# A four-layer graph network: one-hots before the first sort, record gathers in layer_0, the second sort in pieces in hop_1 with half of the sweep

## The chip, the cores and the metric

One core of one Trainium2 chip. The metric is device time in microseconds (us): 5082.21 for the kernel before, median of 3 runs (5076.52 to 5084.85). Engines: PE (TensorE), DVE (VectorE), ACT (ScalarE), POOL (GpSimd), SP (SyncE).

## The reference, cut to what matters

```python
x = layernorm(x + segment_sum(w * (x @ W0)[dst], src, N) + b0)     # layer 0
# layer 1: self loops added, two hops, D^-1/2 A D^-1/2, then W1, b1
for _ in range(2):
    h = zeros.at[row].add(edge_weight * h[col])
x = layernorm(x + h @ W1.T + b1)
# layer 2: m = [x[dst], x[src]] @ W_pre.T + b_pre; max, min, mean, std of m
# by dst, times 1, log-degree and its inverse; W_post, W_lin
x = layernorm(x + (concat(x, scaled) @ W_post.T + b_post) @ W_lin.T + b_lin)
# layer 3: mean of x[src] by dst
x = layernorm(x + relu(mean @ W_l.T + b + x @ W_r.T))
```

N = 100000 rows of 128 floats, 25000 edges (src, dst, weight).

## The kernel before, in words

A row without edges needs no other row. **The sweep** (dense, from L738) computes all four layers for all 100000 rows in 196 steps of 512 columns, 49 steps in each of layer_0, hop_1, hop_2 and layer_2, and stores them to out. In a step, pe_first (L809 to L812) centres and projects, pe_var0 (L816), pe_second (L820, L822) and pe_rows (L828, L830) follow; between them stand squares and roots on ACT and dve_first (L876), dve_second (L882), dve_third (L894, L899) on VectorE. sq, spread, z1 and z2 have one buffer each.

**The edge part** computes the rows that have edges, in 49 steps of 512 slots of the sorted edge list, and writes its rows over those of the sweep. A step is four tiles of 128: GpSimd gathers four or eight times 128 rows by an indirect DMA (L172; onto what is there, L177) or scatters them (L182), TensorE turns the tiles, and a scan on VectorE sums them along the list (L1420, L1630, L1848, L2051), with a row of 0 and 1 (keep_row) that ends each segment. Its six blocks end at a barrier each:

- prepare (L212): SP copies x_wide into nodes; a bitonic sort of 32768 keys on VectorE sorts the edges by src (sort(0), from L589, exchanges L612 and L613; TensorE turns the list, L506 and L511); GpSimd gathers the 196 tiles of edge records (first_recs) by the sorted ids; one-hots (L687) and their matmuls (L539, eight a tile over 196 tiles) count degrees; a scan (L693) and look-ups make aux, which SP writes into nodes in pieces of 16 bytes (L352); sort(1) sorts by dst.
- layer_0 (L980): per step 8 gathers (xd, xs); w_row comes from a list w_line.
- hop_1 (L1269): GpSimd gathers onto own rows of u (4 per step), and per step 4 record tiles (taken_recs, L172) by the second sort's ids.
- hop_2 (L1430): 4 accumulating gathers (vd) a step, W1, the norms and the layer-2 rows y1, z and y3 of the source slots. At its start inv_n_line is written in pieces of 4 bytes (L1511), ahead of the first load.
- layer_2 (L1679): 8 gathers (y1d, zs); messages, extremes, sums, projections.
- layer_3 (L1912): 12 transfers: gather y2s, scatter_src (rows y3 of the source slots into out), scatter_dst.

**Order.** Each engine runs a list written by hand: stepped(steps, [(lag, stage), ...]) calls at every place each stage for step place − lag, in the order of the table. Buffers (4, in layer_3 8) and semaphores couple the engines; GpSimd waits in layer_0 for the projection of step j − 3, in layer_2 for the message of j − 3.

## Time and profile before

| | |
|---|---|
| median of 3 runs | 5082.21 us |
| profiled execution | 5080.48 us, span 5078.8 us |
| PE busy | 3362.4 us (66%) |
| DVE busy | 3051.4 us (60%) |
| ACT busy | 2117.4 us (42%) |
| POOL busy | 2405.7 us (47%) |
| granted PE clock, mean | 0.82 |

The table sums over blocks of different limits, so no share says what bounds the kernel; read it block by block. Busy POOL time is the issuing of DMAs, and the 0.3 us between two of them is not counted.

### The profile page before, as it was taken

The numbers are of one execution on the slowest core, as the hardware profiler recorded it, in microseconds if no ns is written. First come the engines' busy times: TensorE is split into PE (matmuls) and PEld (weight loads), VectorE is DVE, ScalarE is ACT, GpSimd is POOL, SyncE is SP. The second block draws the span as 40 slices with busy tenths as digits, with TensorE's granted clock in tenths as the row PEclk, the third lists the DMA queues.
The fourth block names the chain that finished last, engine by engine and source line by source line (L and its number), as shares of the span: only waits on it lengthen the run. The fifth ranks groups of instructions, "written<-read, shape, count | busy, mean of one in ns | idle before, by whom it ended". The sixth has DMA issues, their size and how long they took to land. (4 is left out here: it accounts for less than half of the span.)

```text
span 5078.8 us, 57367 instructions
## 1 busy us (share of the span) xinstructions
PE 3362.4 (66%) x14088; PEld 2021.5 (40%) x14088; DVE 3051.4 (60%) x11638; ACT 2117.4 (42%) x6647; POOL 2405.7 (47%) x2180
## 2 busy tenths in 40 slices
PE   3119428888875677628888884999999993333323
PEld 2007313444432333315555553555555552222222
DVE  7008838999994444427777774777777772212223
ACT  0000006777773454426666663455555551111111
POOL 2760024555525888833333333333333306666665
PEclk6559759999997988868888887999999995555555
DMA  9433695666656555596666663343433423223321
GB/s 325 111 2 2 6 50 164 188 184 185 185 168 121 125 126 126 121 73 147 161 150 155 153 153 100 103 115 113 113 113 113 112 73 107 79 76 88 89 77 50
DMA packets 901836, 597.19 MB, mean 118 GB/s; under 512 B 243579, under 2 KB 797363, under 8 KB 900606
## 3 DMA queue, kind: packets, MB, share of 16 engines
q1 hardware_dynamic: 788606, 481.97, 40.3%
q0 software_dynamic: 112896, 111.55, 10.7%
q8 instruction: 115, 1.88, 0.1%
q14 instruction: 219, 1.79, 0.1%
HBM read 377.97 MB, written 274.49 MB: 128 GB/s over the span
## 5 line engine op out<-in xcount | busy, mean ns | idle before, releaser
L177 POOL DMA_INDIRECT vd<-v_all,hop_id x196 | 302.9, 1546 | 540.2 <-DMA vd<-v_all 494.2
L172 POOL DMA_INDIRECT xd<-nodes,first_recs x196 | 196.5, 1003 | 643.8 <-POOLq L200 355.2
L172 POOL DMA_INDIRECT y1d<-y_all,own_id x196 | 196.0, 1000 | 590.0 <-PE bank L1767 462.4
L539 PE MATMUL double<-onehot 128*98 128x256 f16 x1568 | 209.2, 289 | 248.9 <-issue 170.0
L809 PE MATMUL double<-xt,center 128*128 128x512 f32 x392 | 231.4, 675 | 207.4 <-DMA xt<-in_x_turned_dram 163.5
L687 DVE TENSOR_SCALAR onehot<-count,digit 128x256 f16<-128x256 f16 (+1 forms) x784 | 179.9, 302 | 276.5 <-remote 220.3
L177 POOL DMA_INDIRECT ud<-u_all,hop_id x196 | 304.2, 1552 | 87.7 <-issue 59.4
L836 ACT ACTIVATE sq<-double,b_c_col 128x512 f32<-128x512 f32 x196 | 132.1, 674 | 498.8 <-PE double L812 275.1
L869 ACT ACTIVATE d_rows<-z,d_shift,d_rstd 128x128 f32<-128x128 f32 x784 | 320.9, 481 | 3.2 <-DVE d_shift L925 2.8
L2051 DVE TENSOR_TENSOR_SCAN agg<-keep_row,agg,bank 128x512 f32<-128x512 f32 x49 | 62.7, 1279 | 401.8 <-DMA out_dram<-d_rows 327.7
L876 DVE SCALAR_TENSOR_TENSOR z<-spread,b_c_col,double 128x512 f32<-128x512 f32 x196 | 144.0, 735 | 256.7 <-ACT spread L841 199.7
L855 ACT ACTIVATE squares<-double 128x128 f32<-128x128 f32 x784 | 205.7, 277 | 196.0 <-PE double L830 88.1
L539 PEld LDWEIGHTS double<-onehot 128*98 128x98 f16 x1568 | 174.0, 131 | 284.7 <-issue 174.5
L882 DVE SCALAR_TENSOR_TENSOR z<-spread,b_c_col,double 128x512 f32<-128x512 f32 x196 | 145.0, 740 | 231.4 <-ACT spread L849 222.8
L172 POOL DMA_INDIRECT y2s<-y_all,y_id x196 | 198.9, 1015 | 177.1 <-POOLq L200 117.7
L816 PE MATMUL double<-sq,mean_of 128*128 128x512 f32 x392 | 237.4, 690 | 60.0 <-ACT sq L836 38.3
L820 PE MATMUL double<-z,two_c 128*128 128x512 f32 x392 | 215.2, 631 | 82.9 <-DVE z L876 44.2
L182 POOL DMA_INDIRECT out_dram<-y_out,dst_rows_id x196 | 192.8, 984 | 162.4 <-ACT y_out L972 106.9
L972 ACT ACTIVATE y_out<-pre,y_shift_sb,y_rstd_sb 128x128 f32<-128x128 f32 x588 | 241.7, 483 | 50.0 <-DVE y_shift_sb L966 34.4
L172 POOL DMA_INDIRECT first_recs<-in_edges_dram,first_id x196 | 196.3, 1002 | 117.5 <-issue 59.4
L172 POOL DMA_INDIRECT zs<-z_slots,z_id x196 | 208.0, 1061 | 60.0 <-issue 60.0
L172 POOL DMA_INDIRECT xs<-nodes,first_recs x196 | 202.9, 1035 | 60.0 <-issue 58.5
(381 smaller groups left out, 9625.8 us busy)
## 6 DMA issues: line engine op xcount, KB each, us to landing
nodes<-in_x_wide_dram SPq DMA_DIRECT2D x8, 6468.0 KB
xt<-in_x_turned_dram SPq DMA_DIRECT2D x196, 256.0 KB, 3.1
keep_row<-keep_line SPq DMA_DIRECT2D x196, 256.0 KB
out_dram<-d_rows SPq DMA_DIRECT2D x196, 256.0 KB, 3.3
y_all<-y_out SPq DMA_DIRECT2D x147, 256.0 KB
w_row<-w_line SPq DMA_DIRECT2D x49, 256.0 KB
u_all<-u_out SPq DMA_DIRECT2D x49, 256.0 KB
u_all<-loc_u_out SPq DMA_DIRECT2D x49, 256.0 KB
```

What stands on the lines that cost most here:

```text
L172: return pool.indirect_dma_start(out=to, out_offset=None, in_=table, in_offset=bass.IndirectOffsetOnAxis(ap=idx, axis=0), bounds_check=bou ...
L177: return pool.indirect_dma_start(out=to, out_offset=None, in_=table, in_offset=bass.IndirectOffsetOnAxis(ap=idx, axis=0), compute_op=ALU.a ...
L182: return pool.indirect_dma_start(out=table, out_offset=bass.IndirectOffsetOnAxis(ap=idx, axis=0), in_=rows, in_offset=None, bounds_check=b ...
L539: mm = pe.matmul(double[q][0:HI_ROWS, c * LO:(c + 1) * LO], onehot[:, side, at:at + HI_ROWS], lo, start=False, stop=True, skip_group_check ...
L687: last = dve.tensor_scalar(onehot[:, t % 2, AT[n]:AT[n] + WIDTHS[n]], count16[:, 0:WIDTHS[n]], digit[:, n, t:t + 1], None, ALU.is_equal)
L809: pe.matmul(a, center[:], xt[:, j % 3], start=True, stop=True)
L816: pe.matmul(a, mean_of[:], sq[:], start=True, stop=True).then_inc(var0, 1)
L820: pe.matmul(b, two_c[:], z1[:], start=True, stop=True)
L855: last = act.activation(squares[:, t], rows2[:, t], ACT.Square, accum_out=q2[:, j % 2, t:t + 1])
L869: last = act.activation(d_rows[:, j % 4, t], z3[:, j % 2, t], ACT.Identity, scale=d_rstd[:, j % 2, t:t + 1], bias=d_shift[:, j % 2, t:t + 1])
L882: dve.scalar_tensor_tensor(out=z2[:], in0=spread[:], scalar=b2_c_col[:], in1=b, op0=ALU.mult, op1=ALU.add).then_inc(made2, 1)
L972: last = act.activation(to[:, t], rows[:, t], ACT.Identity, scale=ln.rstd_sb[:, j % 2, t:t + 1], bias=ln.shift_sb[:, j % 2, t:t + 1])
```

## The change

prepare: one-hots come first, then the first sort; neither record gathers, w_line nor the second sort are left in it. layer_0: POOL gathers the records too, 12 indirect DMAs a step; SP writes 512 weights of w_line a step and loads one place later. dense: two buffers for sq, spread, z1, z2, four for xt, banks as an argument, two more semaphores. hop_1: 98 dense steps; edge stages at every second place; the second sort in 64 pieces; no record gathers. hop_2: record gathers ahead of the accumulating ones; inv_n_line at the end, turned on PE; its lists and logarithm too. layer_2: no dense part, scatter_src moved in from layer_3, so 12 transfers a step (layer_3: 8), TensorE's banks doubled. Tables of all engines are reordered. The diff, cut:

```diff
+def one_in(n, which, stage, j):
+    if j % n == which:
+        stage(j // n)
...
+def parts_of_sort(most):
+    parts = []
+    for merge in range(1, ID_BITS + 1):
+        sides = ((COLUMNS, merge),) if merge <= 8 else ((ACROSS, merge - 8), (REST, 8))
+        for side, bits in sides:
+            parts += [(side, merge, falling(top, max(top - most + 1, 0))) for top in range(bits - 1, -1, -most)]
+    return parts
+SORT_PARTS = parts_of_sort(2)
+IDS_AT = 1 + len(SORT_PARTS)
+FLAGS_AT = IDS_AT + 2
...
+            def exchange(dve, bit, done):
+                dve.wait_ge(sorted_to, done)
+                a = sorting[done % 2][:].rearrange("p (g u r) -> p g u r", u=2, r=1 << bit)
+                to = sorting[(done + 1) % 2][:].rearrange("p (g u r) -> p g u r", u=2, r=1 << bit)
+                dve.tensor_tensor(to[:, :, 0, :], a[:, :, 0, :], a[:, :, 1, :], ALU.min)
+                dve.tensor_tensor(to[:, :, 1, :], a[:, :, 0, :], a[:, :, 1, :], ALU.max).then_inc(sorted_to, 1)
...
-                for n in range(4):
-                    sp.wait_ge(recs_in[n], 16 * TILES // 4)
-                sp.dma_start(w_line.bitcast(I32).rearrange("(t p a) -> p t a", p=P, a=1), first_recs[:, :, 2:3],
-                             allow_slow_non_contiguous=True).then_inc(lines_out, 16)
...
-                pool.wait_ge(ids_ready[0], 1)
-                for t in range(TILES):
-                    gather(pool, first_recs[:, t, :], edges, first_id[:, t:t + 1], recs_in[t % 4], bound)
...
-                sort(1, tile_id)
...
+                s0.start(dve, key_in, place_id)
+                for merge in range(1, 9):
+                    s0.merge_columns(dve, merge, falling(merge - 1))
+                for merge in range(9, ID_BITS + 1):
+                    s0.merge_rows(dve, merge, falling(merge - 9))
+                    s0.merge_rest(dve, merge, falling(7))
+                s0.ids(dve, first_id)
+                s0.flag_ends(dve, False)
+                s0.take_ends(dve, ends[0])
...
+        def dense(sem, room, start, steps, banks):
...
+            of_var0, of_p1, of_var1, of_p2, rows2, rows3 = banks
+            rows2, rows3 = four(rows2), four(rows3)
+            var_free = root1 if of_var0 is of_var1 else root0
+            p1_free = made2 if of_p1 is of_p2 else made1
...
+                    wait(pe, loaded[j % 4], 16 * (j // 4 + 1))
+                    wait(pe, var_free, j)
+                    pe.matmul(of_var0, center[:], xt[:, j % 4], start=True, stop=True).then_inc(centred0, 1)
+                    wait(pe, p1_free, j)
+                    pe.matmul(of_p1, one_c, xt[:, j % 4], start=True, stop=False)
+                    pe.matmul(of_p1, bias3[:, B_ONE:B_ONE + D], ones3[:], start=False, stop=True).then_inc(first, 1)
...
                 def act_sq0(act, j):
-                    wait(act, first, j + 1)
-                    wait(act, var1, j)
-                    act.activation(sq[:], a, ACT.Square, bias=b0_c_col[:]).then_inc(sq0, 1)
+                    wait(act, centred0, j + 1)
+                    wait(act, var0, j - 1)
+                    act.activation(sq0_sb[:, j % 2], of_var0, ACT.Square, bias=b0_c_col[:]).then_inc(sq0, 1)
...
+        single = [double[0][:, 0:512], double[0][:, 512:1024], double[1][:, 0:512], double[1][:, 512:1024]]
+        shared = (single[0], single[1], single[0], single[1], single[2], single[3])
...
-                for j in range(NSTEP):
+                bound_recs = pool.to_reg(SLOTS - 1)
+                def gather_recs(j):
+                    for t in range(T):
+                        tile = T * j + t
+                        gather(pool, first_recs[:, tile, :], edges, first_id[:, tile:tile + 1], recs_in[j % 4], bound_recs)
+                def gather_x(j):
                     side = j % 4
+                    wait(pool, recs_in[side], 64 * (j // 4 + 1))
                     wait(pool, projected, j - 3)
                     wait(pool, aux_kept, j - 3)
                     for t in range(T):
                         tile = T * j + t
                         gather(pool, xd[:, side, t], nodes, first_recs[:, tile, 1:2], gathered[side], bound)
                         gather(pool, xs[:, side, t], nodes, first_recs[:, tile, 0:1], gathered[side], bound)
+                stepped(NSTEP, [(0, gather_recs), (2, gather_x)])
...
+                def write_w(j):
+                    wait(sp, recs_in[j % 4], 64 * (j // 4 + 1))
+                    sp.dma_start(w_line[j * STEP:(j + 1) * STEP].bitcast(I32).rearrange("(t p a) -> p t a", p=P, a=1),
+                                 first_recs[:, T * j:T * (j + 1), 2:3], allow_slow_non_contiguous=True)\
+                        .then_inc(line_out[j % 4], 16)
                 def load(j):
+                    wait(sp, line_out[j % 4], 16 * (j // 4 + 1))
...
-                    (1, load), (0, partial(dn.load, sp)), (5, store), (5, partial(dn.store, sp)), (6, store_y1)])
+                    (0, write_w), (2, load), (1, partial(dn.load, sp)), (6, store), (6, partial(dn.store, sp)), (7, store_y1)])
...
+            dn = dense(sem, room, NSTEP, 2 * NSTEP,
+                       (bank[2][:], single[0], single[1], single[0], single[2], single[3]))
+            s1 = sorter(sem, bank[3][:, 0:COLS], bank[3][:, COLS:2 * COLS])
...
-                stepped(NSTEP, [(0, gather_u), (3, gather_recs)])
-                for t in range(T):
-                    pool.wait_ge(recs_in[t], 16 * NSTEP)
+                stepped(NSTEP, [(0, gather_u)])
...
+                def store_lines(j):
+                    if j == FLAGS_AT + 1:
+                        sp.wait_ge(s1.flags, 3)
+                        for line, what in ((keep_line[1], keep_all), (low_line, low_all), (high_line, high_all)):
+                            sp.dma_start(line.rearrange("(p c) -> p c", p=P), what[:]).then_inc(lines_out, 16)
...
+                def sort_turns(j):
+                    if 1 <= j < IDS_AT:
+                        side, merge, bits = SORT_PARTS[j - 1]
+                        if side == ACROSS and merge - 9 in bits:
+                            s1.turn_in(pe, merge)
+                        if side == REST and 7 in bits:
+                            s1.turn_out(pe, merge)
+                    if j == IDS_AT:
+                        s1.turn_ids(pe)
...
+                def sort_part(j):
+                    if j == 0:
+                        dve.wait_ge(keys_set, 1)
+                        s1.start(dve, sort_in, tile_id)
+                    if 1 <= j < IDS_AT:
+                        side, merge, bits = SORT_PARTS[j - 1]
+                        if side == COLUMNS:
+                            s1.merge_columns(dve, merge, bits)
+                        if side == ACROSS:
+                            s1.merge_rows(dve, merge, bits)
+                        if side == REST:
+                            s1.merge_rest(dve, merge, bits)
...
+                    (1, partial(dn.dve_stats, dve)), (0, sort_part), (2, partial(one_in, 2, 0, scan))])
...
+                stepped(NSTEP, [(0, gather_recs), (0, gather_v)])
...
-                sp.dma_start(inv_n_line.rearrange("(t p a) -> p t a", p=P, a=1),
-                             inv_n[:].rearrange("p (t a) -> p t a", a=1), allow_slow_non_contiguous=True)\
-                    .then_inc(line_out, 16)
...
+                sp.wait_ge(line_copied, 1)
+                for n in range(2):
+                    sp.dma_start(inv_n_line[n * HALF_LIST:(n + 1) * HALF_LIST].rearrange("(t p) -> t p", p=P),
+                                 line_rows[0:TILES // 2, n, :]).then_inc(line_out, 16)
...
+                pe.wait_ge(inverse, 1)
+                pe.wait_ge(z_made, NSTEP)
+                for n in range(2):
+                    some = slice(n * (TILES // 2), (n + 1) * (TILES // 2))
+                    mm = pe.transpose(bank[0][0:TILES // 2, n * P:(n + 1) * P], inv_n[:, some], ident[:])
+                mm.then_inc(line_turned, 1)
...
+                def scatter_src(j):
+                    wait(pool, src_rows_in[j % 4], 16 * (j // 4 + 1))
+                    for t in range(T):
+                        tile = T * j + t
+                        scatter(pool, out, src_rows_id[:, tile:tile + 1], src_rows[:, j % 4, t], src_scattered[j % 4],
+                                bound_out)
+                stepped(NSTEP, [(0, gather_both), (2, scatter_src)])
...
+                def load_src_rows(j):
+                    wait(sp, src_scattered[j % 4], 64 * (j // 4))
+                    sp.dma_start(src_rows[:, j % 4], by_slot(y3_slots, j)).then_inc(src_rows_in[j % 4], 16)
                 stepped(NSTEP, [
-                    (5, partial(dn.store, sp)), (5, store), (0, load), (0, partial(dn.load, sp))])
-                dn.all_stored(sp)
+                    (1, load_src_rows), (5, store), (0, load)])
...
-                    wait(pe, messages_out, 2 * j)
-                    pe.matmul(bank[0][:], w_dst_t, own_turned[:, j % 2], start=True, stop=True)
...
-                stepped(NSTEP, [(0, gather_y2), (1, scatter_src), (5, scatter_dst)])
+                stepped(NSTEP, [(0, gather_y2), (5, scatter_dst)])
```

GpSimd in layer_0, two steps after the start; before, pairs of gathers only:

```order
L172 DMA xd<-nodes,first_recs 128x132
L172 DMA xs<-nodes,first_recs 128x132
L172 DMA xd<-nodes,first_recs 128x132
L172 DMA xs<-nodes,first_recs 128x132
L172 DMA xd<-nodes,first_recs 128x132
```

and now:

```order
L223 DMA first_recs<-in_edges_dram,first_id 128x4 x4
L223 DMA xd<-nodes,first_recs 128x132
L223 DMA xs<-nodes,first_recs 128x132
L223 DMA xd<-nodes,first_recs 128x132
L223 DMA xs<-nodes,first_recs 128x132
```

Four record gathers stand ahead of each step's eight.

TensorE in hop_1 (L1353 turns ud, L1360 turns agg back); before, from one turn to the next:

```order
L1353 MATMUL bank<-ident,ud 128x128 x4
L809 MATMUL double<-xt,center 128x512
L811 MATMUL double<-xt,made_w 128x512
L812 MATMUL double<-ones,bias 128x512
L1360 MATMUL bank<-ident,agg 128x128 x4
L816 MATMUL double<-sq,mean_of 128x512
```

and now, where L1434 and L1441 are those turns and L337 turns the list of the second sort:

```order
L1441 MATMUL bank<-ident,agg 128x128 x4
L859 MATMUL bank<-xt,center 128x512
L861 MATMUL double<-xt,made_w 128x512
L862 MATMUL double<-ones,bias 128x512
L866 MATMUL bank<-sq_sb,mean_of 128x512
L880 MATMUL double<-ident,z_16843 128x128 x4
L883 MATMUL double<-made_w,z_16843 128x128 x4
L337 MATMUL bank<-ident,sorting 128x128 x2
L871 MATMUL double<-z_16842,two_c 128x512
L874 MATMUL double<-sq_sb,mean_of 128x512
L1434 MATMUL bank<-ident,ud 128x128 x4
```

pe_var0 (L866) now follows pe_first (L859 to L862) at the same place, where it had lag 1, and the sort's turn stands between two dense stages.

## Rows read from the trace of the kernel before

**Rows 1.** Windows of the six blocks: PE, PEld, DVE, ACT, POOL busy (count), PEclk, DMA, GB/s
```profile
0.00:712.00 712.00, 253.95 (x1740) 200.56 (x1740) 359.04 (x1410) 12.33 (x29) 207.82 (x219) 0.65 0.65 81
712.00:1533.00 821.00, 648.63 (x2450) 312.13 (x2450) 718.84 (x3334) 545.78 (x1911) 399.71 (x393) 0.96 0.61 174
1533.00:2191.00 658.00, 436.30 (x1519) 217.84 (x1519) 300.35 (x1002) 309.90 (x1079) 503.33 (x392) 0.87 0.57 120
2191.00:3106.00 915.00, 688.43 (x3185) 449.32 (x3185) 659.15 (x2900) 571.01 (x1718) 302.93 (x196) 0.84 0.65 141
3106.00:4198.00 1092.00, 1037.57 (x3969) 617.54 (x3969) 788.47 (x2210) 534.01 (x1568) 404.03 (x392) 0.98 0.38 107
4198.00:5078.80 880.80, 297.48 (x1225) 224.06 (x1225) 225.52 (x785) 144.39 (x343) 587.90 (x588) 0.56 0.29 81
```

**Rows 2.** Windows of shorter stretches, same columns
```profile
200.00:300.00 100.00, 8.70 (x37) 6.74 (x38) 4.99 (x20) 0.00 (x0) 76.73 (x77) 0.50 0.05 2
400.00:500.00 100.00, 92.31 (x758) 77.56 (x756) 86.24 (x381) 0.00 (x0) 0.00 (x0) 1.00 0.08 1
812.00:1437.00 625.00, 524.09 (x1998) 253.16 (x1999) 585.44 (x2719) 444.74 (x1559) 324.59 (x320) 0.99 0.66 186
1600.00:2100.00 500.00, 353.50 (x1234) 175.94 (x1232) 240.58 (x807) 251.78 (x880) 404.33 (x315) 0.89 0.56 126
3300.00:4100.00 800.00, 800.00 (x3093) 478.60 (x3092) 611.67 (x1724) 414.34 (x1219) 309.56 (x301) 1.00 0.40 114
```

**Rows 3.** GpSimd's groups from 1600 to 2100 us, in hop_1
```profile
L177 POOL DMA_INDIRECT ud<-u_all,hop_id x158 | 245.2, 1552 | 48.1 <-issue 48.1
L172 POOL DMA_INDIRECT taken_recs<-second_recs,second_id x157 | 159.7, 1017 | 47.8 <-issue 47.8
```

**Rows 4.** Timeline of TensorE in layer_3
```profile
4635.19 0.37 PE L2016 MATMUL double<-turned_w,agg 128*128 128x128 f32 x1 [2.42 <-issue]
...
4650.55 2.08 PE L2008 MATMUL double<-turned_w,own_turned 128*128 128x128 f32 x8
```

**Rows 5.** Scans of VectorE in stretches: duration, first and last start
```profile
L2051 DVE TENSOR_TENSOR_SCAN agg<-keep_row,agg,bank x28: 1278/1279/1280, 4499.5 to 4981.8; 128x512 f32<-128x512 f32 x28
...
L1848 DVE TENSOR_TENSOR_SCAN agg<-rows,agg,msg x38: 1284/1284/1284, 3319.1 to 4094.3; 128x512 f32<-128x512 f32 x38
```

**Rows 6.** Timeline of preparation
```profile
8.18 0.29 DVE L589 TENSOR_SCALAR centred<-key_in 128x256 f32<-128x256 int32 x1
...
34.21 0.59 PE L499 MATMUL bank<-b_alone_col,center 128*128 128x1 f32 x2
...
105.76 0.52 DVE L687 TENSOR_SCALAR onehot<-count,digit 128x256 f16<-128x256 f16 x2
...
563.34 2.29 DVE L693 TENSOR_TENSOR_SCAN inclusive<-chunks,double 98x1024 f32<-98x1024 f32 x1 [1.17 <-PE double L539]
...
582.79 0.95 SPq L352 DMA_DIRECT2D nodes<-aux  x1
```

**Rows 7.** SyncE's queue at the start of hop_2
```profile
2194.53 46.15 SPq L1489 DMA_DIRECT2D vd<-v_all  x1
```

**Rows 8.** Scans of hop_1 before its record gathers begin
```profile
L1420 DVE TENSOR_TENSOR_SCAN agg<-keep_row,agg,bank x5: 1255/1264/1266, 1584.5 to 1619.6; 128x512 f32<-128x512 f32 x5
```

**Rows 9.** VectorE's groups from 583 to 676 us, the second sort
```profile
L612 DVE TENSOR_TENSOR sorting<-sorting 128x128 f32<-128x128 f32 x120 | 35.1, 292 | 4.2
```

**Rows 10.** Scans of three whole blocks: count, first and last start
```profile
L1420 DVE TENSOR_TENSOR_SCAN agg<-keep_row,agg,bank x49: 1252/1265/1281, 1573.4 to 2165.8; 128x512 f32<-128x512 f32 x49
...
L1630 DVE TENSOR_TENSOR_SCAN agg<-keep_row,agg,bank x49: 1278/1279/1281, 2257.8 to 3078.3; 128x512 f32<-128x512 f32 x49
...
L2051 DVE TENSOR_TENSOR_SCAN agg<-keep_row,agg,bank x49: 1278/1279/1281, 4210.9 to 5041.8; 128x512 f32<-128x512 f32 x49
```

**Rows 11.** Timeline of TensorE in hop_2, two places
```profile
2644.63 1.13 PE L816 MATMUL double<-sq,mean_of 128*128 128x512 f32 x2
...
2677.92 2.00 PE L816 MATMUL double<-sq,mean_of 128*128 128x512 f32 x2
```

609 lines of the change are left out of this document (311 added, 298 removed).

## The prediction, made before the changed kernel ran

> **What bounds the kernel now.** I read the windows of the six blocks first [rows 1]. Each block ends at a barrier, so their times add, and each has a limit of its own. In preparation no engine is busy for much over half of the 712 us; GpSimd's 207.82 us of gathers are the first thing to look at. In layer_0 the busiest is VectorE (718.84 of 821 us), in hop_1 GpSimd (503.33 of 658), in layer_2 TensorE (1037.57 of 1092, and 800.00 of 800 in its middle [rows 2]), in layer_3 GpSimd (587.90 of 880.80). In hop_2 nothing is above 76%.
>
> Then GpSimd's groups [rows 3]: a plain gather takes 1017 ns and 0.30 us of issue (47.8 us over 157), together 1.32 us; an accumulating one 1552 ns and 0.30, together 1.85 us. GpSimd does nothing else, so its floor per step is a count: 4 × 1.85 + 4 × 1.32 = 12.7 us in hop_1.
>
> Then what a stream of gathers does to TensorE. From 200 to 300 us GpSimd issued 77 of them without a pause, and TensorE completed 37 instructions in 100 us; from 400 to 500, with no gathers, 758 [rows 2]. Layer_3 shows it in one place [rows 4]: while GpSimd streams, a single matmul of 0.37 us at 4635.19 stands behind 2.42 us of idle time in which TensorE waits for nothing that the trace shows ("issue"); at 4650.55 the stream has paused and eight go in 2.08 us. I call this starving. It ends itself, since consumers that fall behind make GpSimd wait: layer_3 issues 12 transfers a step, 12 × 1.31 = 15.7 us, and its scans in the middle come every 17.9 us (27 intervals of 482.3 us) [rows 5]. The other 2.2 us are GpSimd's pauses.
>
> **Preparation, 712 to 390 us.** The timeline [rows 6] reads as a chain: first sort 8.18 to about 105; one-hots from 105.76 to 563.34; then 19.4 us to the write of aux into nodes at 582.79, which with what follows it runs to the block's end, 129 us. One-hots need neither sort nor gathers, and start instead when TensorE has prepared the weights at 34.5 us. 94.75 tiles are counted in the 100 us without gathers (758 matmuls at 8 a tile), 1.055 us each: 196 take 207 us, where 458 are spent now; the gathers that starve them are gone. Sum: 34.5 + 207 + 19.4 + 129 = 390. The first sort now runs beneath the write of aux (97.5 us in 129). Its cover matters: were that write shorter than 98 us, the sort would set the end. **That the second sort leaves costs and saves nothing here**: today it is the one beneath the write. Named for the second sort, this part's gain is in fact the gathers' and the first sort's.
>
> **layer_0, 821 to 1004.** GpSimd now issues 12 plain transfers per step, 15.7 us, beside VectorE's 15.6 us (320 transfers, so 40 steps, in 625 us [rows 2]). Two limits of one height, and now without the pauses that GpSimd has today (8 transfers, 10.5 us of 15.6). The pauses come back as stalls: layer_3's 2.2 us is the nearest row, but TensorE issues 2450 / 49 = 50 instructions a step here and 25 there [rows 1], so I take 3.0: pace 18.7. Bounds: 15.7, if nothing is starved, and 15.7 + 15.6 = 31, if nothing overlaps. 48 × (18.7 − 15.6) = 149; twelve gathers that stand ahead of the first rows, 16; stores one place deeper, one step, 19. The per-step write of 512 four-byte weights stands on SP ahead of loads and stores: the like write of 25088 held SP's queue for 46.15 us [rows 7], 0.94 us for a forty-ninth, at most 2 if it repeats a fixed start; SP has room. Of what waits behind it (load, lag 2; stores) nothing is due within a step. 821 + 149 + 16 + 19 = 1005, say 1004.
>
> **hop_1, 658 to 924.** It now holds 98 dense steps. GpSimd's part falls to 4 × 1.85 = 7.4 us per two places and stops binding. The dense loop's own pace is the question. Before the record gathers begin, hop_1 already runs a dense step in 8.8 us (35.1 us over four intervals [rows 8]), so 97 × 8.8 = 854. Double buffers can shorten that; the sort pieces lengthen it. An exchange is two instructions of 0.29 us [rows 9], a place holds at most two exchanges and a sign or copy, 1.6 us of VectorE; VectorE has 240.58 us busy in 500 [rows 2], 6.1 us per 12.7, so one dense step, half a scan and a sort piece make about 7. TensorE: 353.50 in 500, 9.0 us per step with its turns, nearer 7.7 with half of them. Both lie under 8.8 by little; bounds 7.7 and 10.5. Start 40.4 us and tail 25.2 as now [rows 10], list writes 5: 924. A late sort piece is behind nothing but the next dense_first on VectorE, and its turn on TensorE sits between two dense stages; each can add a wait.
>
> **hop_2, 915 to 808.** The accumulate loop's first load is issued at 2194.53 but held 46.15 us behind the 4-byte write of inv_n_line (L1511) [rows 7]; that write leaves the start: −46. At the end two transposes, a copy, rows of 512 bytes, the lists and the logarithm add 16. Pace now 17.1 us (820.5 over 48 [rows 10]); GpSimd with the record gathers needs 12.7 of it, and below 15 TensorE and VectorE stand (688.43 and 659.15 over 49 steps, 14.0 and 13.5). Whole stretches run with the same matmuls at half speed: two L816 matmuls take 1.13 us at one place and 2.00 at another [rows 11], TensorE's clock at its 2.4 and 1.2 GHz levels (granted 0.84 over the block). I take 15.5 for the reordered tables, bounds 14.0 and 18.2: 48 × 1.6 = −77. 915 − 46 + 16 − 77 = 808.
>
> **layer_2, 1092 to 1021.** Pace 20.95 us, TensorE without a gap (775.2 over 37 [rows 5]). The dense part is worth 6 to 7 us of it (hop_1's 9.0 us a step less eight transposes, some 1.3 us, is 7.7 at 0.89 of the clock [rows 2]), so TensorE keeps 14 to 15. But GpSimd goes from 8 to 12 transfers: 16.0 us, again continuous, and SP loads src_rows ahead of them. As in layer_0 I add about 3: 19.2. 48 × (19.2 − 20.95) = −84, one step more of lag +13. Bounds 16.0 and 31.
>
> The Trainium skill has a rule that speaks against this part (Perfetto Trace Analysis, Matmul Optimizations): "The matmul engine dynamically scales power based on utilization", so matmuls should stand back to back. By that rule alone, at the lower level (2.00 for 1.13 us [rows 11]) 14.5 us would become 25.7, and the sum 4803 + 48 × 6.5 = 5115. The trace agrees in direction, 1.00 granted in the middle of layer_2 now and 0.56 in layer_3 [rows 1, 2]; a stage with 14.5 us of matmuls in 19.2 lies between them.
>
> **layer_3, 881 to 655.** 8 transfers instead of 12: 10.4 + 2.2 = 12.6 us where the mean is 17.3 (830.9 over 48 [rows 10]): 48 × −4.7 = −226.
>
> **Sum:** 390 + 1004 + 924 + 808 + 1021 + 655 = 4802, with 1.7 us around the span (5080.48 against 5078.8) **4803**. The profiled run is 1.7 us under the median of 5082.21, so nothing is corrected. In short: 322 us gained in preparation and 226 in layer_3, much of it handed back in layer_0 and hop_1.
>
> **Rivals.** *A, no starving outside preparation:* pauses in bursts of 12 suffice, as those between today's bursts of 8 do. Then layer_0 855, layer_2 872, layer_3 549: 4803 − 149 − 149 − 106 = **4400**. For it: with bursts of 8 layer_0's TensorE gets through 1998 matmuls in 625 us and keeps VectorE's 15.6 us [rows 2]. Against it: layer_3 does, with 12. The Trainium skill (SBUF — State Buffer, "SBUF: two separate sides") says that only the port shared by VectorE and GpSimd contends and "PE, ACT, and DVE's dedicated pair never wait on anyone"; by that rule A would hold everywhere; the 37 against 758 instructions speak against it.
>
> *B, slower:* in layer_0 and layer_2 a full GpSimd queue starves TensorE before it starves itself, so bursts and catching up alternate, one step in two. Pace 23 in both, halfway between 15.7 and 31: 48 × (4.3 + 3.8) = +388, **5190**. It turns the sign from about 22 us in both.
>
> *C, hop_1's dense chain:* sort pieces and a lower clock (0.87 there today [rows 1]) make a step 10.5 us: 97 × 1.7 = +165, **4968**. The shared bank of p1 and p2 speaks for it.
>
> *D, it does not do what it says:* the second sort was hidden, so its move is worth 0; that is in the sum already.
>
> **Chances.** Forecast 0.52, A 0.17, C 0.18, no change 0.02 (partial sums of B and the others meeting at 5082; 0.2%, 10 us, is about what a measurement can tell), B 0.11. Faster 0.87, same 0.02, slower 0.11. Range: A's 4400 with a little room below to 5080, which holds forecast, A, C, and leaves B out.
>
> **What would show it.** Preparation at 390 with about 760 matmuls per 100 us from 40 us on; scans of layer_0 18 to 19 us apart with single matmuls behind idle time by "issue" in between; hop_1's steps 8.8; first vd gather of hop_2 46 us earlier; layer_2's TensorE below 0.9 busy; layer_3 12.6 a step. Wrong is the forecast if layer_0 keeps 15.7 (A) or reaches 22 (B).

## The result and the profile after

The changed kernel takes 4623.51 us (median of 8 runs, 4597.29 to 4636.79) where the kernel before takes 5082.19 (median of 8 runs beside it); the ratio is 0.9095 (95% interval 0.9073 to 0.9116), 459 us less. The forecast was 4803 with a range of 4390 to 5080: inside the range, 180 us under the forecast, which had 279 us of gain.

The windows of the six blocks of the changed kernel (columns as in [rows 1]):

```profile
0.00:395.60 395.60, 225.35 (x1704) 181.36 (x1704) 285.00 (x1127) 12.32 (x29) 11.20 (x23) 0.80 0.92 144
395.60:1494.30 1098.70, 757.15 (x2450) 371.92 (x2450) 707.22 (x3333) 544.88 (x1911) 622.26 (x588) 0.83 0.71 131
1494.30:2282.90 788.60, 717.46 (x2682) 346.56 (x2682) 608.61 (x2215) 566.86 (x1960) 304.48 (x197) 0.97 0.57 133
2282.90:3046.50 763.60, 602.40 (x3187) 387.95 (x3187) 650.76 (x2900) 573.53 (x1718) 505.84 (x392) 0.97 0.69 171
3046.50:4013.60 967.10, 778.46 (x2842) 477.88 (x2842) 549.81 (x1278) 276.02 (x687) 684.12 (x588) 0.90 0.43 116
4013.60:4623.80 610.20, 276.22 (x1225) 214.49 (x1225) 225.46 (x785) 143.85 (x343) 393.76 (x392) 0.61 0.29 81
```

Against the forecast (us):

| block | before | forecast | measured | off by |
|---|---|---|---|---|
| preparation | 712 | 390 | 395.6 | +6 |
| layer_0 | 821 | 1004 | 1098.7 | +95 |
| hop_1 | 658 | 924 | 788.6 | −135 |
| hop_2 | 915 | 808 | 763.6 | −44 |
| layer_2 | 1092 | 1021 | 967.1 | −54 |
| layer_3 | 881 | 655 | 610.2 | −45 |

The first and last start of each block's scan, which answer to [rows 5, 10]:

```profile
L1260 DVE TENSOR_TENSOR_SCAN agg<-keep_row,agg,msg x49: 1269/1275/1308, 441.9 to 1467.9; 128x512 f32<-128x512 f32 x49
...
L1538 DVE TENSOR_TENSOR_SCAN agg<-keep_row,agg,bank x49: 1261/1272/1275, 1551.0 to 2273.3; 128x512 f32<-128x512 f32 x49
...
L1758 DVE TENSOR_TENSOR_SCAN agg<-keep_row,agg,bank x49: 1278/1280/1281, 2299.2 to 3015.9; 128x512 f32<-128x512 f32 x49
...
L2000 DVE TENSOR_TENSOR_SCAN agg<-rows,agg,msg x49: 1282/1284/1320, 3076.3 to 3980.9; 128x512 f32<-128x512 f32 x49
...
L2187 DVE TENSOR_TENSOR_SCAN agg<-keep_row,agg,bank x49: 1278/1280/1281, 4026.8 to 4586.1; 128x512 f32<-128x512 f32 x49
```

Divided by 48 intervals, a step takes 21.4 us in layer_0 (forecast 18.7). The forecast set that against the 15.6 of a middle stretch; over the whole block the kernel before took 16.2, from this line:

```profile
L1182 DVE TENSOR_TENSOR_SCAN agg<-keep_row,agg,msg x49: 1270/1272/1284, 726.7 to 1503.9; 128x512 f32<-128x512 f32 x49
```

A step takes 15.05 in hop_1, which is 7.52 for a dense step (8.8), 14.9 in hop_2 (15.5), 18.85 in layer_2 (19.2) and 11.65 in layer_3 (12.6).

Preparation went as drawn. The timeline, answering to [rows 6], has the scan of the counts at 246.19 (563.34 before) and the write of aux at 265.66, with the first sort starting at 265.40 beneath it and its last copies at 355.92:

```profile
246.19 2.29 DVE L729 TENSOR_TENSOR_SCAN inclusive<-chunks,double 98x1024 f32<-98x1024 f32 x1 [1.17 <-PE double L657]
...
265.40 0.29 DVE L317 TENSOR_SCALAR centred<-key_in 128x256 f32<-128x256 int32 x1
...
265.66 92.85 SPq L505 DMA_DIRECT2D nodes<-aux  x4
358.56 32.04 SPq L509 DMA_DIRECT2D keep_line<-keep_all  x1
...
355.92 0.43 DVE L397 COPY ends<-bank 128x98 f32<-128x98 f32 x2 [0.78 <-PE bank L364]
```

In hop_2 the first load is issued at 2282.98 and no longer held ([rows 7] 46.15 us); the first scan comes 16.3 us after the block's start, 66.8 before.

**GpSimd's pauses in layer_0 stayed.** The forecast had a stream without them. Of GpSimd's waits, before from 812 to 1437 us, now from 600 to 1400:

```profile
POOL xd L172 <- PE bank L1116: 215.1, 40, 7.0
POOL xd L223 <- issue: 226.2, 150, 10.9
```

Before, 8 transfers (10.5 us) are followed by a pause of 5.4 us. Now 12 transfers (16.5 us) are followed by one of 5.1: of the 226.2 us, 38 pauses make up 192, the others are the usual 0.3 between two transfers. Burst and pause stand one behind the other, so four more transfers lengthen the step by their own time.

**Layer_2 has a shape that its mean hides.** Two stretches of its scan, nine scans each, that share three scans: 125.4 us for eight intervals in the first, 15.7 each, and 164.1, 20.5 each, in the second:

```profile
L2000 DVE TENSOR_TENSOR_SCAN agg<-rows,agg,msg x9: 1282/1284/1285, 3433.8 to 3559.2; 128x512 f32<-128x512 f32 x9
...
L2000 DVE TENSOR_TENSOR_SCAN agg<-rows,agg,msg x9: 1282/1284/1284, 3526.0 to 3690.1; 128x512 f32<-128x512 f32 x9
```

Most intervals are 15.4; three times in the block there is one of 43 to 45 beside some of 16 to 24, and among the first four are 35.5 and 27.6. Windows of TensorE and GpSimd inside a good stretch and inside one of the stalls:

```profile
3200.00:3320.00 120.00, 114.71 (x433) 71.23 (x434) 81.16 (x190) 42.51 (x108) 95.93 (x80) 0.97 0.53 139
3366.00:3396.00 30.00, 2.67 (x10) 1.26 (x9) 3.49 (x14) 1.06 (x3) 22.14 (x23) 0.61 0.35 89
```

GpSimd issues without a pause in both; TensorE is 114.71 of 120 us busy in the first and 2.67 of 30 in the second. The timeline of the stall, TensorE, then ScalarE, then GpSimd:

```profile
3368.58 0.60 PE L1916 MATMUL bank<-ident,y1d 128*128 128x128 f32 x4
3397.45 1.22 PE L1922 MATMUL bank<-own_turned,turned_w 128*128 128x512 f32 x1 [28.27 <-ACT own_turned L1952]
```

```profile
3396.81 0.58 ACT L1952 COPY own_turned<-bank 128x512 f32<-128x512 f32 x1 [24.56 <-DMA z_slots<-z_out]
```

```profile
3393.87 0.98 POOL L233 DMA_INDIRECT out_dram<-src_rows,src_rows_id  x1 [0.30 <-issue]
3401.51 1.04 POOL L223 DMA_INDIRECT y1d<-y_all,own_id  x1 [6.66 <-PE bank L1924]
```

TensorE's turn ends at 3369.2, and ScalarE's copy, which waits for it and for nothing later, starts 27.6 us afterwards, 2 us after GpSimd's last issue. The releaser that the trace names for ScalarE (a DMA of the block before) cannot be one. Either TensorE's semaphore reached ScalarE late or ScalarE itself was held; the trace does not tell these apart. The end of the stream is not needed for it: in e10 below VectorE starts as late while GpSimd goes on issuing.

GpSimd is slow there itself. In layer_2 its gathers are no longer 1.00 and 1.06 us:

```profile
L233 POOL DMA_INDIRECT out_dram<-src_rows,src_rows_id x183 | 214.7, 1173 | 87.3 <-issue 54.6 <-DMA src_rows<-y_slots 32.6
L223 POOL DMA_INDIRECT y1d<-y_all,own_id x180 | 209.4, 1163 | 75.1 <-issue 53.9 <-PE bank L1924 21.2
L223 POOL DMA_INDIRECT zs<-z_slots,z_id x180 | 208.9, 1161 | 54.9 <-issue 54.9
```

12 × (1.165 + 0.30) = 17.6 us of issuing per step, where TensorE needs 15.4. So the gathers fall behind, TensorE comes to wait, and then the stall follows; that is the reading which e4 below tests. The long transfers stand beside certain instructions of VectorE:

```profile
3304.01 1.90 POOL L223 DMA_INDIRECT zs<-z_slots,z_id  x1 [0.30 <-issue]
3306.22 1.64 POOL L233 DMA_INDIRECT out_dram<-src_rows,src_rows_id  x1 [0.30 <-issue]
3308.16 1.50 POOL L233 DMA_INDIRECT out_dram<-src_rows,src_rows_id  x1 [0.31 <-issue]
3309.97 0.99 POOL L233 DMA_INDIRECT out_dram<-src_rows,src_rows_id  x1 [0.30 <-issue]
```

```profile
3305.14 0.69 DVE L2015 TENSOR_TENSOR var<-agg_sq,rows 128x512 f32<-128x512 f32 x1
3305.75 1.28 DVE L2030 TENSOR_TENSOR_SCAN agg_max<-rows,agg_max,msg 128x512 f32<-128x512 f32 x1
3306.95 1.26 DVE L2033 TENSOR_TENSOR_SCAN agg_min<-rows,agg_min,msg 128x512 f32<-128x512 f32 x1
3308.12 0.67 DVE L2020 TENSOR_TENSOR var<-var,mean_sq 128x512 f32<-128x512 f32 x1
```

These read two operands from SBUF. The Trainium skill (SBUF — State Buffer, "SBUF: two separate sides") says that the port pair shared by VectorE and GpSimd is taken for a whole instruction, by VectorE for one with two SBUF inputs against a GpSimd instruction that reads SBUF. The rows agree: the transfers beside them are 1.5 to 1.9 us long, the next 0.99. Not each such instruction does it: in layer_0 of the kernel before, the scan L1182 has two SBUF operands too, and 85 of the 89 gathers beside it keep their 1.0 us. e8 below tests it.

### The profile page after: what moved, and what is told of

Read it like the earlier page. It is cut to its first block and busy times, and to the rows that moved or that the text cites. A ratio compares the mean times of both kernels' runs of the same rounds, so it can differ in the third digit from the quotient of the medians.

```text
span 4623.8 us, 58244 instructions
## 1 busy us (share of the span) xinstructions
PE 3357.0 (73%) x14090; PEld 1980.2 (43%) x14090; DVE 3026.9 (65%) x11638; ACT 2117.5 (46%) x6648; POOL 2521.7 (55%) x2180
## 5 line engine op out<-in xcount | busy, mean ns | idle before, releaser
L223 POOL DMA_INDIRECT first_recs<-in_edges_dram,first_id x196 | 231.9, 1183 | 415.5 <-issue 415.5
L861 PE MATMUL double<-xt,made_w 128*128 128x512 f32 x392 | 242.9, 705 | 116.4 <-DVE z L938 82.8
L223 POOL DMA_INDIRECT y1d<-y_all,own_id x196 | 226.0, 1153 | 146.4 <-issue 125.2
L233 POOL DMA_INDIRECT out_dram<-src_rows,src_rows_id x196 | 232.1, 1184 | 102.1 <-issue 58.0
L2000 DVE TENSOR_TENSOR_SCAN agg<-rows,agg,msg 128x512 f32<-128x512 f32 x49 | 62.9, 1285 | 341.2 <-ACT msg L1958 264.2
L932 DVE SCALAR_TENSOR_TENSOR z<-spread,b_c_col,double 128x512 f32<-128x512 f32 x196 | 145.9, 744 | 181.4 <-ACT spread L894 109.9
L223 POOL DMA_INDIRECT taken_recs<-second_recs,second_id x196 | 201.2, 1027 | 95.6 <-issue 59.4
L859 PE MATMUL double<-xt,center 128*128 128x512 f32 x196 | 107.8, 633 | 180.4 <-DMA xt<-in_x_turned_dram 81.6
L883 PE MATMUL double<-made_w,z 128*128 128x128 f32 x1568 | 231.4, 296 | 0.0
L951 DVE SCALAR_TENSOR_TENSOR h<-made_w,e,double 128x128 f32<-128x128 f32 x784 | 219.2, 341 | 4.9 <-issue 1.3
```

The source lines that it names most:

```text
L223: return pool.indirect_dma_start(out=to, out_offset=None, in_=table, in_offset=bass.IndirectOffsetOnAxis(ap=idx, axis=0), bounds_check=bou ...
L233: return pool.indirect_dma_start(out=table, out_offset=bass.IndirectOffsetOnAxis(ap=idx, axis=0), in_=rows, in_offset=None, bounds_check=b ...
L859: pe.matmul(of_var0, center[:], xt[:, j % 4], start=True, stop=True).then_inc(centred0, 1)
L861: pe.matmul(of_p1, one_c, xt[:, j % 4], start=True, stop=False)
L883: mm = pe.matmul(rows3[:, t], z2[:, j % 2, t * P:(t + 1) * P], w_r_c, start=True, stop=True)
L932: dve.scalar_tensor_tensor(out=z1[:, j % 2], in0=spread0[:, j % 2], scalar=b1_c_col[:], in1=of_p1, op0=ALU.mult, op1=ALU.add).then_inc(mad ...
```

## The experiments

Twelve runs in three groups of four, each group on a chip of its own. The unedited change took 4772 us on the second chip, 3% more than in its own comparison; the kernel before took 5142.67 there, so the ratio is 0.927 (0.924 to 0.930) and not 0.9095. The blocks that an experiment leaves alone differ from those of the profile above in the same way, so a run is compared by block with a kernel of its own group that leaves that block unedited. Even so an unedited layer_0 took 1184.7 and 1154.7 us in two runs on the second chip (e5, e8), and 1110.7 and 1089.5 on the third (e11, e12): a difference of 30 us in this block tells nothing.

### Record gathers, layer_0

**e1**: the gathers go back to preparation, behind the first sort.

```diff
+                pool.wait_ge(s0.ids_ready, 1)
+                for t in range(TILES):
+                    gather(pool, first_recs[:, t, :], edges, first_id[:, t:t + 1], recs_in[t % 4], bound)
...
-                stepped(NSTEP, [(0, gather_recs), (2, gather_x)])
+                stepped(NSTEP, [(0, gather_x)])
...
```

> All 196 record gathers go back from layer_0 to preparation, behind the first sort (the one-hots stay first); everything else as in the change. Theory S (each record gather in layer_0 costs TensorE time by starving it): layer_0's scans come every 14.7 us, as the last three intervals of the changed kernel do, where no record gather is left; layer_0 about 780 us instead of 1099.5, preparation longer by the gathers' 196 x 1.3 = 256 us less what the aux write still covers, about 620; together 95 us less than the changed kernel, about 4530. Rival K (the reordered tables and the lower clock cost the time, not the gathers): layer_0 keeps about 21 us a step, and the total is 4623 + 225 = about 4850.

4769.86 us. Layer_0 977.9 us against 1171.5 in e4, whose layer_0 is unedited: −194; preparation 619.0 against 433.8: +185. A step takes 19.2 us, not 14.7. Both expectations were half right: the gathers cost about 4 us a step (23.0 in e4), and another 3.0 us over the 16.2 of the kernel before remain without them.

**e2**: the four record gathers wait for the end of a dense step, which was to make 8 and 4 of 12 transfers.

```diff
                 def gather_recs(j):
+                    wait(pool, dn.in_rows, j - 4)
...
-                stepped(NSTEP, [(0, gather_recs), (2, gather_x)])
+                stepped(NSTEP, [(2, gather_x), (0, gather_recs)])
```

> Layer_0 alone: the four record gathers of a step wait for the end of a dense step on TensorE, so that a burst of 12 becomes one of 8 and one of 4. Theory S in its form 'the length of a burst starves': a step falls from 21.4 to 16 to 18 us, layer_0 by 150 to 250 us, total 4380 to 4480. Form 'every gather costs its own time': step 20 to 22, total 4600 to 4640. Rival R (GpSimd's own time plus its wait for buffers sets the pace): an added wait makes it slower, 22 to 24 us a step, total 4650 to 4750.

4800.27 us, layer_0 1202.9 (1171.5), 23.5 us a step: no gain, and a difference as large as that between two unedited runs. The edit did not do what it was for. GpSimd now pauses ahead of the record gathers, and the eight gathers of rows follow them at once, so 32 of the 33 bursts from 700 to 1500 us are still of 12:

```profile
902.59 1.00 POOL L223 DMA_INDIRECT first_recs<-in_edges_dram,first_id  x1 [8.72 <-PE double L883]
...
906.50 1.00 POOL L223 DMA_INDIRECT first_recs<-in_edges_dram,first_id  x1 [0.30 <-issue]
907.80 1.00 POOL L223 DMA_INDIRECT xd<-nodes,first_recs  x1 [0.30 <-issue]
```

Whether the length of a burst matters was not tested.

**e3**: six buffers for xd and xs.

```diff
-            xd = room("xd", [P, 4, T, WIDE])
-            xs = room("xs", [P, 4, T, WIDE])
+            xd = room("xd", [P, 6, T, WIDE])
+            xs = room("xs", [P, 6, T, WIDE])
...
-                    wait(pool, projected, j - 3)
-                    wait(pool, aux_kept, j - 3)
+                    wait(pool, projected, j - 5)
+                    wait(pool, aux_kept, j - 5)
```

> Layer_0 alone: six buffers instead of four for the gathered rows, GpSimd may run two steps further ahead. Theory S: no gain, 21 us a step or more (GpSimd streams with fewer pauses), total 4610 to 4800. Rival R (GpSimd waits for buffers because the chain from gather to projection is longer than three steps): the pauses of 3 to 5 us go, pace 16.5 to 18, total 4400 to 4480.

4747.17 us, layer_0 1131.1 (1171.5), 22.0 us a step against 23.0: 40 us and a pace far from the rival's 16.5 to 18, little more than two unedited runs differ by. More buffers do not bring the time back.

**e5** is the changed kernel again, as a base.

> The changed kernel itself, unedited, as the base for the runs beside it. Both theories: the blocks' lengths of its profile, within 1 to 3%: the four runs before it stood on a chip whose unedited blocks (preparation 433, layer_0 1171) were longer than those of the profile (395.6, 1098.7).

4772.02 us; preparation 431.4, layer_0 1184.7, hop_1 788.6, hop_2 767.1, layer_2 958.0, layer_3 646.9. Layer_0 and preparation are 8 and 9% longer than in the profile, layer_3 6%, more than the 1 to 3% that was expected.

**e6**: the tables of TensorE, ScalarE and VectorE in layer_0 as before the change (here TensorE's).

```diff
-                    (1, partial(dn.pe_var0, pe)), (2, project), (2, locate), (1, turn),
-                    (1, partial(dn.pe_second, pe)), (0, partial(dn.pe_first, pe)), (1, partial(dn.pe_rows, pe))])
+                    (1, partial(dn.pe_var0, pe)), (1, turn), (1, partial(dn.pe_second, pe)),
+                    (0, partial(dn.pe_first, pe)), (1, partial(dn.pe_rows, pe)), (1, project), (1, locate)])
```

> Layer_0 alone: the tables of TensorE, ScalarE and VectorE go back to those of the kernel before, with the record gathers still in layer_0. Theory K (the order costs the time: TensorE's pe_second and pe_first now stand next to each other, so it waits for dve_second between them, 110.7 us over 38 steps in e1): a step falls from about 22 to 17 to 19 us, layer_0 by 150 to 200 us. Theory S (the record gathers cost it): a step stays at 21 to 24 us.

4711.94 us, 60 less than e5; layer_0 1110.2, −74.5 against e5 and −44.5 against e8, and 21.5 us a step, which is theory S's range. Theory K gives part of it, half of what it expected at most.

**e7**: both, gathers in preparation and the old tables.

> Record gathers in preparation and layer_0's old tables. Both theories together: layer_0 as in the kernel before, 15.6 us a step and 780 to 820 us, preparation 590 to 620 us: 100 to 150 us under the unedited change. If layer_0 stays at 19 us a step, neither the gathers nor the order explains it, and the double buffers of the sweep or the per-step write of the weights does.

4654.35 us, 118 less than e5, as expected; preparation 616.3. Layer_0 takes 861.0, over the expected 780 to 820, and 16.8 us a step where the kernel before, on its chip, took 16.2. So gathers with the old tables cost 1110.2 − 861.0 = 249 us of layer_0, 227 of them in the pace (21.5 against 16.8, 4.7 us a step) and the rest at the start; the tables cost 45 to 75 us with the gathers in place. Moving the gathers out of layer_0 costs 185 us of preparation, so it gains 58 us in the sum (e6 against e7). The scans of layer_0 in e6 and in e7:

```profile
L1260 DVE TENSOR_TENSOR_SCAN agg<-keep_row,agg,msg x49: 1270/1283/1331, 479.2 to 1513.0; 128x512 f32<-128x512 f32 x49
...
L1259 DVE TENSOR_TENSOR_SCAN agg<-keep_row,agg,msg x49: 1270/1283/1285, 641.9 to 1448.9; 128x512 f32<-128x512 f32 x49
```

The windows of layer_0 in the change again, in e6 and in e7 (columns as in [rows 1]):

```profile
435.00:1600.00 1165.00, 793.31 (x2450) 393.65 (x2450) 701.43 (x3279) 536.56 (x1883) 591.85 (x586) 0.80 0.72 122
```

```profile
435.00:1500.00 1065.00, 749.13 (x2368) 348.77 (x2369) 683.42 (x3172) 523.69 (x1820) 604.84 (x586) 0.80 0.76 130
```

```profile
620.00:1430.00 810.00, 632.47 (x2356) 303.45 (x2357) 678.62 (x3147) 516.57 (x1807) 406.92 (x390) 0.96 0.91 169
```

With the record gathers TensorE's granted clock is 0.80, without them (and the old tables) 0.96, as in [rows 1] before. In the profile of the change (0.83) the 2450 matmuls of the block keep TensorE busy for 757 us where it was 649 in [rows 1]. How much of that lies on the chain was not tried.

### The stream and TensorE, preparation

**e9**: from e7, the first sort ahead of the one-hots again; the record gathers wait for the last one-hot.

```diff
+                pool.wait_ge(s0.ids_ready, 1)
+                pool.wait_ge(counted, TILES)
                 for t in range(TILES):
                     gather(pool, first_recs[:, t, :], edges, first_id[:, t:t + 1], recs_in[t % 4], bound)
...
```

> From e7: in preparation the first sort stands ahead of the one-hots again, as in the kernel before, but the record gathers wait until the last one-hot is counted. Theory S: sort to 105 us, one-hots undisturbed 207 us to about 315, gathers from there 257 us beside the aux write, end of preparation about 575 to 590 instead of 616; total about 4620. If one-hots take much more than 207 us without gathers beside them, something else than the gathers slowed them in the kernel before.

**e10**: e9 without its second wait.

```diff
                 pool.wait_ge(s0.ids_ready, 1)
-                pool.wait_ge(counted, TILES)
```

> e9 without the one wait of GpSimd for the last one-hot: the gathers start at 105 us and run beside the one-hots, the work of every engine is the same. Theory S (the stream of gathers starves TensorE): one-hots take about 458 us as in the kernel before, preparation about 710 us (on this chip up to 750), total 120 to 160 us over e9, although GpSimd is done 200 us earlier. Rival (the streams overlap well, and the slow one-hots of before had another reason): preparation shorter than e9's, about 500.

e9 takes 4544.15 us, e10 4705.05. Both windows from 105 to 330 us, e9, then e10:

```profile
105.00:330.00 225.00, 194.55 (x1575) 163.06 (x1573) 194.18 (x801) 3.13 (x3) 10.36 (x11) 0.96 0.30 99
```

```profile
105.00:330.00 225.00, 34.39 (x160) 26.86 (x160) 19.53 (x81) 0.00 (x0) 172.47 (x173) 0.52 0.38 99
```

and the scan that follows the last one-hot, e9, then e10:

```profile
L751 DVE TENSOR_TENSOR_SCAN inclusive<-chunks,double x2: 2277/2282/2287, 315.7 to 319.0; 98x1024 f32<-98x1024 f32 x2
```

```profile
L751 DVE TENSOR_TENSOR_SCAN inclusive<-chunks,double x2: 2276/2281/2286, 562.5 to 565.8; 98x1024 f32<-98x1024 f32 x2
```

One wait on GpSimd is the only difference, no work is added or removed, and 173 gathers in 225 us bring TensorE from 1575 matmuls to 160. It is hardly TensorE itself that is slow there. One tile of e10, VectorE, TensorE, VectorE:

```profile
188.46 0.96 DVE L745 TENSOR_SCALAR onehot<-count,digit 128x256 f16<-128x256 f16 x4 [21.45 <-remote]
189.47 1.94 PE L673 MATMUL double<-onehot 128*98 128x256 f16 x8 [20.47 <-issue]
210.85 1.02 DVE L745 TENSOR_SCALAR onehot<-count,digit 128x256 f16<-128x256 f16 x4 [21.44 <-remote]
```

TensorE starts 0.05 us after VectorE's last one-hot and does its eight matmuls in 1.94 us, at a granted clock of 0.52. VectorE, which waits for TensorE's count of tiles and for nothing else, starts 19.4 us after them, though GpSimd issues on; in e9 the same start comes 0.04 us after the last matmul. The delay grows as the stream lasts, from 1.0 us at 115 us over 8.3 at 146 to 19.3 to 19.5 from 188 to 345 us. So what the prediction calls starving is, in this stage, a handover from TensorE to the next engine that comes late. Whether the semaphore is late or VectorE is held, at the port that it shares with GpSimd for one, was not tried; in layer_2's stall it is ScalarE that starts late. The one-hots take 209 us alone and 457 beside the gathers. Preparation is 589.2 us in e9 and 746.9 in e10.

### The scatters in layer_2

**e4**: two of the four scatters of src_rows per step in layer_2, two in layer_3.

```diff
                 def scatter_src(j):
                     wait(pool, src_rows_in[j % 4], 16 * (j // 4 + 1))
-                    for t in range(T):
+                    for t in range(2):
...
```

> Of the four scatters of src_rows per step two stay in layer_2 and two go back to layer_3: 10 transfers a step in each. Theory S with saturation (in layer_2 12 transfers of 1.15 + 0.30 us take 17.4 us where TensorE needs 15.4, so TensorE comes to wait, and then is starved for some 30 us; three such episodes of about 50 us): with 10 transfers, 14.5 us, no episode, 15.4 us a step, layer_2 about 805 instead of 969; layer_3 2 x 49 x 1.31 = 128 us longer, about 740; total about 4590. Rival (the episodes come from something that GpSimd's load does not set): layer_2 stays at 930 to 970 and the total is about 4740.

4766.71 us. Layer_2 833.4 us (957 to 968 in the runs that leave it alone, on that chip and the next), layer_3 764.8 (640.5 to 642.4): about −126 and +123, nothing in the sum, where 36 us of gain were expected. With 10 transfers a step takes 16.1 us, TensorE's clock is granted at 0.95, and after the first four intervals none is above 22.5 us. The stalls are gone, so GpSimd's load sets them, as theory S has it:

```profile
3166.80:4000.20 833.40, 752.60 (x2842) 464.95 (x2842) 549.11 (x1278) 275.44 (x687) 578.71 (x490) 0.95 0.42 122
4000.20:4765.00 764.80, 280.35 (x1225) 213.78 (x1225) 225.65 (x785) 144.33 (x343) 490.19 (x490) 0.58 0.28 79
```

**e8**: the scans of the extremes read the messages from PSUM, so without their bias; TensorE waits for them before it writes the bank again.

```diff
-                    dve.tensor_tensor_scan(agg_max[:, par], rows[:, par, LOW], msg[:], agg_max[:, 1 - par, last_of],
+                    dve.tensor_tensor_scan(agg_max[:, par], rows[:, par, LOW], bank[2 + par][:], agg_max[:, 1 - par, last_of],
...
+                    wait(pe, found_min, j - 1)
```

> Layer_2 alone: the scans of the maximum and the minimum read the messages from PSUM, before the bias is added to them, instead of from SBUF. Theory P (an instruction of VectorE with two inputs in SBUF holds up GpSimd's issue of a DMA, by up to its own 1.28 us: 92 of 95 transfers that overlap L2030 are longer than 1.15 us, none of 55 that overlap the scan of hop_2, which reads PSUM): mean of the y1d and zs gathers from 1.15 to about 1.05 us, 12 transfers 16.2 instead of 17.4 us, so episodes of waiting rarer: layer_2 40 to 120 us shorter. Rival (the long transfers come with the scans but not from them): mean and layer_2 unchanged, or longer by TensorE's added wait for the scans.

4841.69 us; layer_2 1023.9 against 958.0 in e5. The gathers from 3300 to 4100 us in e5, then in e8:

```profile
L223 POOL DMA_INDIRECT y1d<-y_all,own_id x165 | 202.6, 1228 | 64.8 <-issue 49.4 <-PE bank L1924 7.8 <-DMA base<-base_slots 7.6
L223 POOL DMA_INDIRECT zs<-z_slots,z_id x165 | 192.4, 1166 | 50.3 <-issue 50.3
```

```profile
L223 POOL DMA_INDIRECT zs<-z_slots,z_id x160 | 169.5, 1059 | 48.8 <-issue 48.8
L223 POOL DMA_INDIRECT y1d<-y_all,own_id x160 | 168.1, 1051 | 58.6 <-issue 47.6 <-PE bank L1925 7.0 <-DMA base<-base_slots 4.1
```

1228 and 1166 ns became 1051 and 1059. Of the transfers beside the scan of the minimum 90 of 95 take over 1.15 us in e5 and none of 93 in e8: whether the scan's second operand lies in SBUF does set how long a transfer's issue takes, as theory P has it. The expectation's count for hop_2 reads the trace wrongly: of the 55 transfers beside that scan 48 are accumulating ones, which take 1.53 to 1.60 us there and 1.55 elsewhere, so none is lengthened, but only the 7 plain ones are under 1.15 us. The block became longer all the same. The typical step is 18.1 us instead of 15.4, with TensorE's added wait the likely reason, so the run does not tell what faster gathers would bring.

### The sort and the banks in hop_1

**e11**: the second sort in one piece ahead of the steps.

```diff
+                for n in range(FLAGS_AT + 2):
+                    sort_part(n)
...
-                    (1, partial(dn.dve_stats, dve)), (0, sort_part), (2, partial(one_in, 2, 0, scan))])
+                    (1, partial(dn.dve_stats, dve)), (2, partial(one_in, 2, 0, scan))])
```

> hop_1 alone: the second sort runs in one piece ahead of the steps instead of in 64 pieces within them. If the pieces are hidden (VectorE 608.74 busy of 788.8): the pace of two places stays at 15.05 us and hop_1 is longer by the sort's 95 us, about 885; total 95 us more than the change. If the pieces lengthen the dense steps by the 0.7 to 1.2 us that a piece keeps VectorE busy: pace about 13.5, hop_1 815 to 830.

4726.89 us; hop_1 860.1 (788 to 789 in the runs that leave it alone), +71, and two places still take 15.10 us (15.05). The 64 pieces are free; in one piece the sort costs 71 us and not the expected 95, perhaps because its start lies beside the first loads.

**e12**: the shared banks for the sweep in hop_1.

```diff
-                       (bank[2][:], single[0], single[1], single[0], single[2], single[3]))
+                       shared)
```

> hop_1 alone: the sweep uses the four shared banks there too, instead of a bank of its own for the first variance. If the forecast's 8.8 us per dense step was too long because of the banks: pace of two places from 15.05 back to 17 to 18 us, hop_1 880 to 930, as forecast (924). If the double buffers in SBUF gave it: pace stays within 0.5 us of 15.05.

4672.51 us; hop_1 802.3, two places 15.34 us. The bank of its own is worth 14 us. That leaves, between 8.8 and 7.5 us per dense step, the two buffers of sq, spread, z1 and z2, the new table, and half the edge work and half the gathers per dense step; they were not tried apart. TensorE is busy for 717.46 of the 788.6 us, 7.3 of 7.5 per dense step, so the pace is TensorE's own work now.

## Why the forecast came out as it did

- **Preparation, right** (390, 395.6): 1.055 us per tile came from a stretch without gathers [rows 2], and the first sort lay under the write of aux. e9 and e10 show the cause that the prediction had put down for the slow one-hots, the gathers, though what comes late is VectorE's start after TensorE and not TensorE's own work.
- **layer_0, mis-sized** (1004, 1098.7). The term "48 × (18.7 − 15.6)" gave 149. Whole block against whole block it measured 48 × (21.4 − 16.2) = 249; start and tail added 29 where 35 were forecast. The step that failed is "without the pauses that GpSimd has today": the pause of 5.4 us a step stayed, at 5.1, and the 12 transfers took 16.5. The gathers cost 4.7 us a step with the old tables (e6 against e7), nearly their own 4 × 1.3 us, where the forecast took 3.0 from layer_3's row, with bounds of 0 and 15.4. The new tables, which the prediction did not cost at all, are worth 0.9 to 1.6 us a step (e8 and e5 against e6). Why the pause does not shrink stays open: more buffers brought little (e3), a lower granted clock (0.83 against 0.96) comes with it, and the picture of a burst of 12 that starves where 8 does not was not tested, since e2 left the bursts whole.
- **hop_1, mis-sized** (924, 788.6). "97 × 8.8" took the pace of a loop with one buffer of each kind for one with two, although the prediction said that double buffers could shorten it. 7.52 it was, outside the stated 7.7 to 10.5; the lower bound, TensorE's work, was read at a clock of 0.89 and the clock granted was 0.97. The sort pieces cost nothing (e11), and banks little (e12). Rival C fell.
- **hop_2** (808, 763.6): the 46 us came as read; the pace is 14.9, the clock granted at 0.97 instead of 0.84.
- **layer_2** (1021, 967.1): mean 18.85 for 19.2, right in size and wrong in shape. It is 15.4, TensorE's own pace, with a slow start and three stalls, which come when GpSimd's 17.6 us a step, lengthened by VectorE, fall behind (e4). It was no steady 3 us.
- **layer_3** (655, 610.2): 11.65 for 12.6; GpSimd's 10.4 and 1.3 of pauses instead of 2.2. The 2.2 were those of a middle stretch (17.9); the block's own mean of 17.3, from which the term was taken, holds 1.6.
- **The rivals.** A (no starving outside preparation) has no support from layer_2's stalls, though nearly all pauses there cost less than forecast. B's 22 us a step, the prediction's own sign that it is wrong, was nearly reached in layer_0 on the chip of the comparison (21.4), passed on two other chips (23.0 in e4, 23.1 in e5), and not reached in layer_2. D, that the second sort's move saves nothing by itself, stands: it was hidden before and is hidden now.

The total was nearer than its terms, which is luck: +101 in the first two blocks and −278 in the others.

The experiments point to a version that beats both kernels. e9 (first sort, undisturbed one-hots, record gathers beside the write of aux, layer_0's old tables) takes 4544.15 us, 0.8878 of the kernel before (0.8850 to 0.8907). The unedited change is not in that group; e11 and e12, less the 71 and 14 us that they add in hop_1, put it at some 4657 us there, an estimate, so e9 is about 2.4% faster. In layer_0 the change lost time by two things, the record gathers (58 us net, e6 against e7) and the new tables (60 us, e5 against e6), and with the record gathers in preparation the first sort belongs ahead of the one-hots again, which is worth 27 us (616.3 in e7, 589.2 in e9, on different chips). Of the places tried, the record gathers cost least beside a DMA write: preparation takes 589.2 us so (e9), and 746.9 with them beside the one-hots (e10), where TensorE and VectorE hand each other tiles.

## What to carry to other kernels

A stream of indirect DMAs costs GpSimd's issue time, and can on top of that delay the engines that run beside it: look in the trace for stretches with and without the stream, compare the matmuls in each and the time from the end of one engine's work to the start of the engine that waits for it, then place the stream beside a transfer or a phase in which no engine waits for TensorE. After an edit to a schedule look in the trace whether the order became what was meant (e2). A step's mean can hide a fast pace with rare stalls, so look at the intervals before putting a pause into every step. Where a loop gets second buffers, its old pace is no sure estimate: in hop_1, with half the edge work per dense step besides, it fell from 8.8 to 7.5 us, in layer_0 (e7) it went from 16.2 to 16.8.

## What the runs showed of the hardware

- A continuous stream of plain gathers (one in 1.3 us) let TensorE do 160 matmuls in 225 us instead of 1575 (e10, e9). The time passes between TensorE's last matmul and VectorE's next start, 19.3 to 19.5 us instead of 0.04, and not between VectorE and TensorE (0.05) or in the eight matmuls of a tile (1.94). In layer_2 the same stream left a busy TensorE alone for over 100 us (114.71 of 120).
- In layer_2's stall ScalarE started 27.6 us after the turn that it waits for, and 2 us after GpSimd's last issue. That a semaphore from TensorE comes late under such a stream fits both; it was not tried by itself.
- Instructions of VectorE with two operands in SBUF can lengthen a gather's issue from 1.0 to between 1.5 and 1.9 us; with one of them in PSUM the mean falls from 1.23 to 1.05 us (e8). In layer_0 of the kernel before such a scan left 85 of 89 gathers at 1.0.
- Unedited, preparation takes 395.6 us in the comparison's profile and 430 to 434 on the chips of the three groups; layer_0 1098.7 there, and 1171.5, then 1154.7 and 1184.7, then 1089.5 and 1110.7 on those chips; hop_1 is 788 to 789 everywhere.
